# A DLRM tower: the MLP run once per pair of tiles, with 256 moving columns

### What is the reference?

```python
e = jnp.stack([tbl_0[ids[:, 0]], ..., tbl_25[ids[:, 25]]], axis=1)      # 2048 x 26 x 128
sd = jnp.einsum('bfd,bd->bf', e, dense)
ss = jnp.einsum('bfd,bgd->bfg', e, e)
pairs = ss[:, iu, ju]                                                   # 325 pairs, iu < ju
h = jnp.concatenate([dense, sd, pairs, dense], axis=1)                  # 2048 x 607
h = jnp.maximum(h @ W_top1 + b_top1, 0.0)                               # 607 x 512
h = jnp.maximum(h @ W_top2 + b_top2, 0.0)                               # 512 x 256
y = h @ W_top3                                                          # 256 x 1
```

### Which lines change?

Layer 1, layer 2 and layer 3 are run once for both tiles of a pair, with 256 moving columns. Layer 1's 512 outputs are computed in two halves of 256, one after the other in the same PSUM bank. The first half stands in the next pair's step0, the second at the head of its step1, and layers 2 and 3 follow in step1. The dense vectors are copied by ScalarE from emb, not from PSUM. The last pair keeps the MLP by tile. The diff is cut: the parts of the last pair that only rename arguments are left out.

```diff
-STAGES = [[[("turn", 0), ("turn", 1)],
-           [("turn", 2), ("turn", 3)],
-           [("turn", 4)]],
-          [[("look", 0), ("turn", 0)],
-           [("look", 1), ("turn", 1), ("look", 2), ("turn", 2)],
+STAGES = [[[("turn", 0), ("turn", 1), ("turn", 2), ("turn", 3), ("turn", 4)]],
+          [[("look", 0), ("turn", 0), ("look", 1), ("turn", 1)],
+           [("look", 2), ("turn", 2)],
            [("look", 3), ("turn", 3), ("look", 4), ("turn", 4)] + [("look", k) for k in range(5, NP)]]]
...
-        xT = [sb(f"xT{q}", [D, P]) for q in range(2)]
+        xT = sb("xT", [D, 2 * P])
...
-        feat = sb("feat", [KP, KT, P])
-        h1 = sb("h1", [P, M1, P])
-        h2 = sb("h2", [P, M2, P])
-        y_sb = sb("y_sb", [1, P])
+        feat = sb("feat", [KP, KT, 2 * P])
+        h1 = sb("h1", [P, M1, 2 * P])
+        h2 = sb("h2", [P, M2, 2 * P])
+        y_sb = sb("y_sb", [1, 2 * P])
...
+        pair_h1 = [psM[:, 0, 2 * n:2 * n + 2, :].rearrange("p a b -> p (a b)") for n in range(2)]
+        pair_h2 = [psM[:, 1, 2 * m:2 * m + 2, :].rearrange("p a b -> p (a b)") for m in range(M2)]
+        pair_y = psM[0:1, 1, 0:2, :].rearrange("p a b -> p (a b)")
...
-                last = nc.scalar.copy(emb[q][:, :, slots[0]:slots[-1] + 1],
-                                      bank[:, 0:len(slots), :].rearrange("d s b -> d b s"))
-                if g == 0:
-                    if not fresh:
-                        act.wait_ge(l1_done, 2 * pair + (q - 1))
-                    last = nc.scalar.copy(xT[q][:, :], bank[:, 0, :])
-                last.then_inc(turn_moved, 1)
+                if g == 0 and not fresh:
+                    act.wait_ge(xT_ready, 2 * pair + (q - 1))
+                nc.scalar.copy(emb[q][:, :, slots[0]:slots[-1] + 1],
+                               bank[:, 0:len(slots), :].rearrange("d s b -> d b s")).then_inc(turn_moved, 1)
+            def copy_dense(pair, q):
+                act.wait_ge(turn_moved, 2 * NG * pair + (NG * q + 1))
+                nc.scalar.copy(xT[:, q * P:(q + 1) * P], emb[q][:, :, 0]).then_inc(xT_ready, 1)
             def place(pair, fresh):
@@ -438,48 +443,81 @@
             def take_features(pair, q, bank=psF):
                 act.wait_ge(feat_turned, 2 * pair + (q + 1))
-                act.wait_ge(l1_done, 2 * pair + q)
-                nc.scalar.copy(feat[:, :, :], bank[0:KP, 0:KT, :]).then_inc(feat_ready, 1)
-            def hidden1(pair, q, where=h1_whole):
-                act.wait_ge(l2_done, 2 * pair + q)
+                if not is_pair(pair, 0):
+                    act.wait_ge(l1_done, 2 * pair)
+                nc.scalar.copy(feat[:, :, q * P:(q + 1) * P], bank[0:KP, 0:KT, :]).then_inc(feat_ready, 1)
+            def hidden1(pair, n):
+                act.wait_ge(l1_done, 2 * pair + (n + 1))
+                act.wait_ge(l2_done, pair)
+                for m in range(2 * n, 2 * n + 2):
+                    nc.scalar.activation(h1[:, m, :], pair_h1[m % 2], ACT.Relu,
+                                         bias=b1s[:, m:m + 1]).then_inc(h1_ready, 1)
+            def hidden2(pair):
+                act.wait_ge(l2_done, pair + 1)
+                act.wait_ge(l3_done, pair)
+                for m in range(M2):
+                    nc.scalar.activation(h2[:, m, :], pair_h2[m], ACT.Relu,
+                                         bias=b2s[:, m:m + 1]).then_inc(h2_ready, 1)
+            def results(pair):
+                act.wait_ge(l3_done, pair + 1)
+                if not is_pair(pair, 0):
+                    act.wait_ge(y_stored, 16 * pair)
+                nc.scalar.copy(y_sb[:, :], pair_y).then_inc(y_copied, 1)
+                act.wait_ge(y_copied, pair + 1)
+                act.dma_start(out[:, bass.ds(2 * pair * P, 2 * P)], y_sb[:, :]).then_inc(y_stored, 16)
...
+            def step0(pair):
+                fill(pair, 0, STAGES[0][0], False, True)
+                take_features(pair - 1, 1)
+                hidden1(pair - 1, 0)
+                place(pair, False)
+            def step1(pair):
+                hidden1(pair - 1, 1)
+                copy_dense(pair, 0)
+                fill(pair, 1, STAGES[1][0], False, True)
+                copy_dense(pair, 1)
+                hidden2(pair - 1)
+                fill(pair, 1, STAGES[1][1], False, True)
+                results(pair - 1)
+                fill(pair, 1, STAGES[1][2], False, True)
+                take_features(pair, 0)
...
+            copy_dense(0, 0)
+            copy_dense(0, 1)
             take_features(0, 0)
-            hidden1(0, 0)
-            step(1, 0, True)
-            step(1, 1, True)
+            step0(1)
+            step1(1)
             with act.Fori(2, PAIRS_OF_TILES - 1) as pair:
-                step(pair, 0, True)
-                step(pair, 1, True)
+                step0(pair)
+                step1(pair)
             final = PAIRS_OF_TILES - 1
...
-                if bank is psF:
-                    pe.wait_ge(y_copied, 2 * pair + q)
+                if bank is psF and q == 0 and not is_pair(pair, 0):
+                    pe.wait_ge(y_copied, pair)
+                elif bank is psF and q == 1:
+                    pe.wait_ge(feat_ready, 2 * pair + 1)
                 for k in range(KT):
                     last = nc.tensor.transpose(bank[0:KP, k, :], packed[:, k * KP:(k + 1) * KP], ident[:, :])
                 last.then_inc(feat_turned, 1)
-            def layer1_dense(pair, q, where=h1_whole):
-                pe.wait_ge(h1_ready, (2 * M1) * pair + M1 * q)
+            def layer1_dense(pair, n):
+                if n == 0:
+                    pe.wait_ge(xT_ready, 2 * pair + 2)
+                pe.wait_ge(h1_ready, M1 * pair + 2 * n)
+                for m in range(2 * n, 2 * n + 2):
+                    nc.tensor.matmul(pair_h1[m % 2], w1x[:, m * P:(m + 1) * P], xT[:, :], stop=False,
+                                     start=(m % 2 == 0))
+            def layer1(pair, n):
+                if n == 0:
+                    pe.wait_ge(feat_ready, 2 * pair + 2)
+                for m in range(2 * n, 2 * n + 2):
+                    for k in range(KT):
+                        last = nc.tensor.matmul(pair_h1[m % 2], w1p[:, k, m * P:(m + 1) * P], feat[:, k, :],
+                                                start=False, stop=(m % 2 == 1 and k == KT - 1))
+                last.then_inc(l1_done, 1)
+            def layer2(pair):
+                for m in range(M2):
+                    for k in range(M1):
+                        if m == 0:
+                            pe.wait_ge(h1_ready, M1 * pair + (k + 1))
+                        last = nc.tensor.matmul(pair_h2[m], w2s[:, k, m * P:(m + 1) * P], h1[:, k, :],
+                                                start=(k == 0), stop=(k == M1 - 1))
+                last.then_inc(l2_done, 1)
+            def layer3(pair):
+                pe.wait_ge(h2_ready, M2 * pair + M2)
+                for k in range(M2):
+                    last = nc.tensor.matmul(pair_y, w3s[:, k:k + 1], h2[:, k, :],
+                                            start=(k == 0), stop=(k == M2 - 1))
+                last.then_inc(l3_done, 1)
...
-            def step(pair, q, looks):
-                pass_on(pair, q, STAGES[q][0], looks)
-                layer2(pair - 1, q)
-                pass_on(pair, q, STAGES[q][1], looks)
-                layer3(pair - 1, q)
-                pass_on(pair, q, STAGES[q][2], looks)
-                layer1_dense(*before(pair, q))
-                turn_features(*before(pair, q))
-                products(pair, q, 0)
-                layer1(*before(pair, q))
-                products(pair, q, 1)
+            def step0(pair):
+                pass_on(pair, 0, STAGES[0][0], True)
+                layer1_dense(pair - 1, 0)
+                turn_features(pair - 1, 1)
+                products(pair, 0, 0)
+                layer1(pair - 1, 0)
+                products(pair, 0, 1)
+            def step1(pair):
+                layer1_dense(pair - 1, 1)
+                layer1(pair - 1, 1)
+                pass_on(pair, 1, STAGES[1][0], True)
+                layer2(pair - 1)
+                pass_on(pair, 1, STAGES[1][1], True)
+                layer3(pair - 1)
+                pass_on(pair, 1, STAGES[1][2], True)
+                turn_features(pair, 0)
+                products(pair, 1, 0)
+                products(pair, 1, 1)
             pe.wait_ge(ident_ready, 1)
             for kind, g in FIRST:
@@ -785,42 +877,42 @@
             pe.wait_ge(*moved(0, (1, "turn", NG - 1)))
             turn_extra(1)
             pe.wait_ge(w1x_ready, 1)
-            layer1_dense(0, 0)
             turn_features(0, 0)
             products(0, 1, 0)
+            products(0, 1, 1)
             pe.wait_ge(w1p_loaded, 32)
-            layer1(0, 0)
-            products(0, 1, 1)
             pe.wait_ge(consts_loaded, 16 * N_CONSTS)
             with pe.Fori(1, PAIRS_OF_TILES - 1) as pair:
-                step(pair, 0, True)
```

(120 more changed lines are left out.)

### What did one profiled run look like?

How to read it: one execution, slowest core, us unless ns; L and a number is a source line. 1 busy time by engine, 2 the same in 40 slices (tenths; PEclk the granted TensorE clock), 3 DMA queues, 4 the chain that set the end, 5 groups by cost and what they waited for, 6 DMA issues and landing times.

```text
span 374.0 us, 14838 instructions
## 1 busy us (share of the span) xinstructions
PE 345.2 (92%) x6476; PEld 322.1 (86%) x6476; DVE 232.8 (62%) x134; ACT 153.7 (41%) x393; POOL 262.1 (70%) x284
## 2 busy tenths in 40 slices
PE   1877997899999999999999999999999999999977
PEld 1766897789998899989998899988999899988875
DVE  4796998187925788087861879247980878612330
ACT  1688272236324443245322363244431554223723
POOL 6777777777777777777777777777777777777100
PEclk9999999999999999999999999999999999999999
DMA  6993479222322233223231323222232212121000
GB/s 164 261 230 83 121 190 253 60 76 75 76 68 63 71 77 70 64 61 80 70 78 49 77 65 81 65 62 71 71 74 61 61 56 56 49 56 53 24 4 2
DMA packets 23798, 31.10 MB, mean 83 GB/s; under 512 B 6706, under 2 KB 17858, under 8 KB 23772
## 3 DMA queue, kind: packets, MB, share of 16 engines
q0 software_dynamic: 8832, 18.11, 18.9%
q1 hardware_dynamic: 14908, 12.62, 13.6%
q10 hardware_dynamic: 32, 0.01, 0.0%
HBM read 30.70 MB, written 0.01 MB: 82 GB/s over the span
## 4 chain that ended last, share of the span: by engine, by line
PE 82%; DVE 9%; issue 5%; ACT 2%; DMA 1%; SPq 0%; ACTq 0%; DVEq 0%
PE psT L647 34%; PE psG L696 13%; PE psM L728 12%; PE psT L666 8%; PE psM L741 7%; DVE hot L547 6%; PE psM L719 3%; DVE low L562 2%; PE psM L749 2%; DMA raw<-tbl 1%; PE psM L709 1%; ACT emb L412 0%; PE psT L728 0%; DVE gram L573 0%; ACT h L452 0%
## 5 line engine op out<-in xcount | busy, mean ns | idle before, releaser
L341 POOL DMA_INDIRECT rows<-tbl,idx x272 | 257.4, 946 | 83.8 <-issue 80.8
L547 DVE TENSOR_TENSOR hot<-ids_here,psR 125x2048 fp32r<-125x2048 int16 (+1 forms) x70 | 169.4, 2451 | 17.0 <-PE psT L647 12.4
L573 DVE STREAM_TRANSPOSE gram<-psG 128x864 f32<-128x864 f32 (+1 forms) x32 | 43.4, 1441 | 110.6 <-PE psG L696 110.6
L647 PE MATMUL psT<-hot,high 125*128 125x256 f32 x596 | 86.8, 289 | 6.6 <-DVE low L562 4.6
L647 PEld LDWEIGHTS psT<-hot,high 125*128 125x128 f32 x596 | 75.7, 189 | 9.7 <-issue 4.9
L647 PE MATMUL psT<-hot,low 125*128 125x256 f32 x596 | 82.7, 282 | 0.0
L647 PEld LDWEIGHTS psT<-hot,low 125*128 125x128 f32 x596 | 76.1, 188 | 0.0
L402 ACT COPY emb<-psT 128x128 f32<-128x128 f32 x70 | 28.5, 407 | 97.2 <-PE psT L647 91.9
L696 PE MATMUL psG<-emb 128*27 128x27 f32 x4096 | 54.7, 193 | 7.9 <-issue 3.1
L696 PEld LDWEIGHTS psG<-emb 128*27 128x27 f32 x4096 | 45.0, 104 | 18.4 <-issue 13.2
L412 ACT COPY emb<-psT 128x512 f32<-128x512 f32 (+1 forms) x80 | 43.6, 557 | 18.2 <-PE psT L666 18.2
(11 more groups left out here) (38 smaller groups left out, 124.4 us busy)
## 6 DMA issues: line engine op xcount, KB each, us to landing
ids_here<-picks SPq DMA_DIRECT2D x70, 64.0 KB, 3.0
rows<-tbl,idx POOLq DMA_INDIRECT x272, 3.1
raw<-tbl SPq DMA_DIRECT2D x6, 448.0 KB
raw<-tbl SPq DMA_DIRECT2D x3, 560.0 KB
rows<-dense SPq DMA_DIRECT2D x16, 64.0 KB
w1p<-w_pairs SPq DMA_DIRECT2D x1, 702.0 KB
gram<-w_dense SPq DMA_DIRECT2D x1, 512.0 KB, 10.2
w2s<-w SPq DMA_DIRECT2D x1, 512.0 KB
```

Of the source, the lines that this page charges most:

```text
L341: pool.indirect_dma_start(out=rows[q][:, s, :], out_offset=None, in_=tables[f], in_offset=bass.IndirectOffsetOnAxis(ap=idx[:, tile, f:f + ...
L547: nc.vector.tensor_tensor(hot[k % HOTS][:, 0:ch, :], ids_here[k][0:KR, :].unsqueeze(1).broadcast_to([KR, ch, 2 * P]), psR[0:KR, row_at[ch] ...
L573: nc.vector.transpose(dst, src).then_inc(gram_turned, 1)
L647: last = nc.tensor.matmul(bank[:, 0:2, :], part, one, start=(m == 0), stop=(m == len(parts) - 1))
```

### How fast was the old version?

| what | value |
|---|---|
| profiled execution, time | 375.77 us |
| its span | 374.0 us |
| TensorE matmul busy | 345.2 us (92%) |
| TensorE weight load busy | 322.1 us (86%) |
| VectorE busy | 232.8 us (62%) |
| ScalarE busy | 153.7 us (41%) |
| GpSimd busy | 262.1 us (70%) |
| layer 1, pair features (L728) | 46.2 us, 372 instructions |
| layer 1, dense part (L719) | 16.4 us, 124 instructions |
| layer 2 (L741) | 31.8 us, 256 instructions |
| ScalarE copy of a group of four turns (L412), mean of one | 0.56 us |
| gather, from issue to landing (median) | 3.1 us |
| share of TensorE in the chain that ended last | 82% |

### What happened to the run time?

New time over old: 1.0354, so slower.

The changed kernel took 393.82 us (median of 4 executions, 387.22 to 407.84) against 376.8 us: slower, ratio 1.0354 with a 95% interval of 1.03 to 1.0408. The ratio compares only executions within 1.5% of the fastest (387.22 and 392.12 us here), and that hides part of the effect: eight executions of the changed kernel, these four and four of a repeat, gave 384.6, 387.2, 392.1, 395.5, 396.3, 396.6, 404.6 and 407.8 us, while those of the kernel before never left 374.5 to 378.1 us.

The account below looks back on a forecast made before the run. TensorE was taken to set the pace from 73 us to about 355 us. Gain -3.9 us, waits +2.1 and start +1.3 summed to -0.5 us, giving 376.8 us, range 374.2 to 379.8.

Parts of the forecast that it names:

- The gain: MLP layers 1 to 3 with wider matmuls: 0.55 us saved a pair, 3.9 us over 7 pairs.
- The dense part, which the prediction took like layer 2: Dense part of layer 1: taken at layer 2's 111 ns an instruction, 4 to 5 ns of it left to halve.
- its 0.3 us: Layer 1's pair features: 24 instructions a pair, each with 13 ns for a wider matmul to save.
- The waits in the new order: Second half of a pair: bunched turns meeting ScalarE copies and waiting for packed, 0.35 us a pair, 2.1 us over six.
- net 0.2 us: Each pair in the loop: 0.55 us saved by wide matmuls, less 0.35 us of waiting.
- The start: Ahead of pair 1: TensorE arrives some 4 us earlier and meets GpSimd's gathers, a cost of 1.3 us.
- The end: Straight-line ends: no term in the sum; longer stalls there only in the strongest slower case, 380 us.
- its way to 380 us: Slower side: bunched turns and packed wait cost about 0.8 us a pair, straight-line ends stall longer; slower had chance 0.24.
- its instructions follow one another without a gap: TensorE in steady state, from 73 us to about 355 us: sets the pace, each float32 matmul being two instructions.

### Why was the prediction wrong?

**The outcome and its cause.** The kernel took 393.8 us where 376.8 us was predicted. The main cause of the loss is not the time of the MLP's matmuls: the change moved TensorE's loop within its program. TensorE's instructions come in pieces of 16 KB, and in the kernel before it keeps the whole loop once it has been round it (no transfer from 116 to 335 us). In the changed kernel, whose start is 64 instructions shorter, a jump back sometimes finds the head of the loop gone. One such miss cost 9.6 us in the profiled execution (two pairs in 97.08 us for 87.48 us): 5.4 us of standing still, then slower turns at half clock, and more stalls of 1.35 and 1.62 us as the pieces came in again. With 64 idle instructions put ahead of the loop the changed kernel (in this form called the padded kernel) took 382.45 us, all four executions within 2.1 us and below the fastest of the eight without them, whose median is 395.9 us. With 188 put ahead of the loop of the kernel before (the shifted kernel), that one went from 376.6 to 410.65 us. Of the 19.3 us between 376.6 and 395.9 us about 13.5 us are this; the other 5.85 us are in the start and the end. The place of the loop isn't all: with the last two looks of a pair put between the halves of the products, and the loop where the changed kernel has it, the kernel took 385.25 us, and its trace had one such miss too. Why the order lowers the loss isn't settled.

The Trainium skill, "Runtime: NRT & Kernel Launch", section "Instruction fetch mechanics", says that TensorE's instruction memory holds 128 KiB, refilled in blocks of 16 KiB or 256 instructions, and that a taken branch to a page outside the current window of two pages waits until that page has been fetched. The trace agrees on the blocks (27 transfers, 0.44 MB) and on the wait (5.42 us), and not on a window of two: the kernel before went round its loop of 1,689 instructions for 219 us without a transfer. By the figures of that section, an estimate, 8 blocks are held; the loops of 1,578 to 1,689 instructions are 6.2 to 6.6 of them, so that a shift of 64 can decide whether 7 or 8 are touched, while further ones are fetched ahead. By the same figures the shifts belong together: counted in the traces, the padded kernel's loop begins behind 1,757 TensorE instructions and that of the kernel before behind 1,758, the changed kernel's behind 1,693, and the shifted kernel's 254 later than that, a block less two. The same section calls the cost of crossing a block mostly hidden; behind the miss it was not, with stalls of 1.35 and 1.62 us as the pieces came in again. Which blocks are dropped, no run here settles. Nor does one settle why the changed kernel's loop of 1,578 instructions misses now and then, where two others that begin at that place against the blocks miss at every jump: the shifted kernel's of 1,689, and that of the changed order with each wide matmul split into two narrow ones, of 1,682 (427.56 us).

**The gain.** Predicted: wide matmuls save 0.55 us a pair. That came out about right. From start to start, layer 1's pair features take 5.20 us a pair (5.74 before), layer 2 3.27 (3.49), layer 3 0.95 (1.06), the dense part 1.98 (1.79): 0.68 us less. But the looks, which did not change, take 19.44 us for 19.24, as those next behind layers 1 and 2 take 1.14 and 1.15 us for 1.05 and 1.03; with them the gain is 0.48 us. The dense part, which the prediction took like layer 2, became longer, and layer 1 gave more than its 0.3 us.

**The waits in the new order.** Predicted: 0.35 us a pair for bunched turns and the wait for packed, net 0.2 us. Undisturbed pairs came in at 43.61 us (the padded kernel, 174.45 us for four) for 43.77 us (175.07 us for four): net 0.16 us. The sum for a pair held, and in part by luck, since no wait for packed shows there. The time is in the bunched turns (2.30 us for 2.17), and in the gap ahead of them at the loop's head, 0.43 us for 0.18, which is a gap "<-issue" and no wait for a copy.

**The start.** Predicted: TensorE comes to pair 1 some 4 us earlier and loses 1.3 us to gathers. This step failed. The changed kernel came to pair 1 2.8 us earlier (70.27 for 73.05 us) and had lost it, and 1.9 us more, by pair 3. The gaps that show there are "<-issue" and none is for a gather: 1.77, 0.76, 1.35 and 0.51 us, and the 18 turns of pair 1 take 4.01 us for 2.46 later. This is a stretch in which the instruction pieces arrive for the first time, with the clock at 0.83 from 70 to 80 us. The new order puts a whole tile's products, 18 turns and the next products close together there, all short instructions. That their density is the reason is argued from the rows and not shown: with the products of the second tile run together, the kernel before had gaps of 1.75 and 1.69 us there and took 376.32 us all the same.

**The end.** The prediction's sum had no term for it (longer stalls at the ends stood only in its way to 380 us), and that failed too. Layer 1 for both tiles of the last full pair now stands behind the loop, 7.2 us (5.20 + 1.98) for one tile's 3.8 us, and the end took 41.98 us for 38.64 us in the padded kernel. The 3.8 us that left the start in exchange brought TensorE to pair 1 only 2.8 us earlier, and the stalls behind that took them. The padded kernel's traced execution, the slowest of its four, is 7.9 us longer in span than the kernel before: +5.2 up to pair 3, of which some belongs to that execution (it came to the last turn ahead of the idle instructions 2.5 us later than the changed kernel, 65.87 for 63.34 us), -0.6 over four pairs, +3.3 at the end. By the medians the padded kernel took 5.85 us more (382.45 for 376.6 us), so even without the misses this change was 1.6% slower.

**The failed step in one sentence.** The prediction read "its instructions follow one another without a gap" as a property of TensorE's work, and so its sum had no term for instructions that arrive late; it was also a property of where the loop lay in the program, and one miss cost 9.6 us.

### What carries over to other kernels?

Before a long loop is changed, or anything ahead of it, look at the transfers on the instruction queue inside the loop. In the kernel before there were none from 116 to 335 us, so the engine held its loop, and a start 64 instructions shorter was enough to put that at risk. When a kernel becomes slower with gaps "<-issue" at the loop's head and with a wide spread, try it with some idle instructions ahead of the loop before judging the change: here that took 13.5 us off the median. And when a change moves work from the start of a program to its end, price both ends: here the end grew by 3.3 us, and the start gave nothing back.

### What did the runs show that was not expected?

- The same loop, instruction for instruction, cost 43.8 or 51.2 us a pair depending on 188 idle instructions ahead of it (the shifted kernel).
- After a miss TensorE's granted clock falls to half: 0.50 over the turns behind the gap of 5.42 us in the changed kernel, and 0.73 from 171.1 to 178 us, gap and turns together, in the shifted kernel, where the loop's jump back came at 170.9 us. So a miss costs more than its gap: 7.4 us a pair in the traced execution of the shifted kernel, 415.74 us, for gaps of 4.5 to 4.9 us. The Trainium skill, "TensorE: Matmul & The Clock Gate", section "HAM oscillation — how this bites in real kernels", describes such a cycle of idling and slow running with waits for DMA; the trace agrees, with instructions in place of data.
- A 256-column float32 matmul instruction of layer 2 took 204 ns from start to start (3.27 us for 16), a little less than twice the 106 ns of the one with 128 columns (1.70 us for 16). Both stand ahead of looks; ahead of turns the narrow one took 111 ns (1.78 us for 16). So a price read from start to start holds only with the same neighbour behind it.
